# Folding a feature-by-node accumulator into node rows: matmuls that load the accumulator itself, in place of staged groups of four columns

## What was changed

The copies to `stage`, on ScalarE and GpSimd, are gone. TensorE waits itself for the last window of the layer, and then takes each of the 100 columns of nodes straight from `acc` as the stationary operand: 32 partitions x 125 elements that lie 100 elements (400 bytes) apart, against a 32 x 32 identity as the moving one. Ten columns fill 320 of the 512 elements of a PSUM bank, and VectorE adds ten columns at once, so that it makes 10 adds of 125 x 320 in place of 25 of 125 x 128. The centring goes on after each 20 columns. The loop is unrolled.

```diff
--- before.py
+++ after.py
@@ -164,8 +164,7 @@
         norm_step, var_step, var_ready, std_ready, h_ready, h_out = (
             sem(n) for n in ("norm_step", "var_step", "var_ready", "std_ready", "h_ready", "h_out"))
 
-        act_staged, pool_staged, folded, added = ([sem(f"{n}{layer}") for layer in (0, 1)] for n in (
-            "act_staged", "pool_staged", "folded", "added"))
+        folded, added = ([sem(f"{n}{layer}") for layer in (0, 1)] for n in ("folded", "added"))
         res_out = sem("res_out")
         si_scaled, feat_staged, turned, turned_copied, si_done, si_added = (
             sem(n) for n in ("si_scaled", "feat_staged", "turned", "turned_copied", "si_done", "si_added"))
@@ -206,13 +205,9 @@
 
         assert JG * D == P and G == 5 and 4 * WN == 1024
 
-        def stage_columns(op, n, k, js, staged):
-
-            for j in js:
-                col = acc[:, 0:N].rearrange("r (p j) -> r j p", p=NP)[:, bass.ds(n * JG + j, 1), :]
-                last = op(stage[j * D:(j + 1) * D, k:k + 1], col)
-            last.then_inc(staged, 1)
-
+        FB = 10
+        FC = J // FB
+        assert FC % CH == 0 and FB % (FC // CH) == 0
 
         span_ready = sem("span_ready")
         wide_free, wide_in, wide_z = ([sem(f"{n}{layer}") for layer in (0, 1)] for n in ("wide_free", "wide_in", "wide_z"))
@@ -331,7 +326,7 @@
             supertiles(sp, RING, load1)
             wide_loads(1, [(idx[:, 0, :], src_t), (ft_sb[0:2 * D, 0, :], ft), (sh_sb[:, 0].rearrange("p g c -> p (g c)"), sh_t)])
 
-            sp.wait_ge(added[1], GR)
+            sp.wait_ge(added[1], FC)
             sp.dma_start(out.rearrange("(p j) d -> p (j d)", p=NP), x_sb[:]).then_inc(res_out, 16)
             sp.wait_ge(res_out, 16)
 
@@ -378,19 +373,7 @@
                                 bass.IndirectOffsetOnAxis(ap=idx[:, 0, u:u + 1], axis=0)).then_inc(wide_z[layer], 16)
             wide_gathers(0, h0_dram, 2)
 
-            def pool_stages(layer):
-                pool.wait_ge((acc0_done, acc1_done)[layer], S)
-                with if_wide(pool):
-                    pool.wait_ge(wide_free[layer], S + 1)
-
-                def stage_share(n, k, first, g):
-                    if not first:
-                        pool.wait_ge(folded[layer], n - GU + 1)
-                        pool.nop(nofuse=True)
-                    stage_columns(pool.tensor_copy, n, k, (3,), pool_staged[layer])
-                groups(pool, stage_share)
-            pool_stages(0)
-            pool.wait_ge(folded[0], GR)
+            pool.wait_ge(folded[0], FC)
             pool.memset(prod2[:, :, :, HV + 3 * MUL:P], 0.0).then_inc(pads_set, 1)
             pool.wait_ge(pads_set, 1)
             pool.memset(acc[:], 0.0).then_inc(cleared, 1)
@@ -398,7 +381,6 @@
             pool.nop(nofuse=True)
             supertiles(pool, RING, gathers(RING, h1_dram, idx1_in, z1_in, msg1_ready, G))
             wide_gathers(1, h1_dram, 3)
-            pool_stages(1)
 
         @block.scalar
         def _(act):
@@ -431,15 +413,6 @@
             act.wait_ge(acc0_done, S)
             with if_wide(act):
                 act.wait_ge(wide_free[0], S + 1)
-
-            def act_stages(staged, folded):
-                def stage_share(n, k, first, g):
-                    if not first:
-                        act.wait_ge(folded, n - GU + 1)
-                        act.nop(nofuse=True)
-                    stage_columns(lambda to, of: nc.scalar.activation(to, of, ACT.Copy), n, k, (0, 1, 2), staged)
-                groups(act, stage_share)
-            act_stages(act_staged[0], folded[0])
 
             act.wait_ge(var_ready, 2)
             nc.scalar.activation(st_std[:], st_eps[:], ACT.Sqrt).then_inc(std_ready, 1)
@@ -502,7 +475,6 @@
                         copy_sums().then_inc(wide_copied, 1)
                 act.wait_ge(wide_free[1], S + 1)
 
-            act_stages(act_staged[1], folded[1])
 
         @block.tensor
         def _(pe):
@@ -554,14 +526,17 @@
 
             def folds(layer):
 
-                def fold(n, k, first, g):
-                    pe.wait_ge(act_staged[layer], n + 1)
-                    pe.wait_ge(pool_staged[layer], n + 1)
-                    if not first:
-                        pe.wait_ge(added[layer], n - GU + 1)
-                    pe.matmul(fold_ps[0:NP, k, 0:P], stage[:, k], id_sb[:], start=True, stop=True
-                              ).then_inc(folded[layer], 1)
-                groups(pe, fold)
+                pe.wait_ge((acc0_done, acc1_done)[layer], S)
+                with if_wide(pe):
+                    pe.wait_ge(wide_free[layer], S + 1)
+                by_column = acc[:, 0:N].rearrange("r (p j) -> r j p", p=NP)
+                for c in range(FC):
+                    if c >= GU:
+                        pe.wait_ge(added[layer], c - GU + 1)
+                    for j in range(FB):
+                        mm = pe.matmul(fold_ps[0:NP, c % GU, j * D:(j + 1) * D], by_column[:, c * FB + j, :],
+                                       id_sb[0:D, 0:D], start=True, stop=True)
+                    mm.then_inc(folded[layer], 1)
             folds(0)
 
             pe.wait_ge(si_scaled, 1)
@@ -576,7 +551,7 @@
 
                 pe.wait_ge(feat_staged, n + 1)
                 if first:
-                    pe.wait_ge(added[0], GR)
+                    pe.wait_ge(added[0], FC)
                 else:
                     pe.wait_ge(si_added, n - GU + 1)
                 pe.transpose(fold_ps[:, k, 0:NP], feat[0:NP, k], id_sb[0:NP, 0:NP]).then_inc(turned, 1)
@@ -846,17 +821,17 @@
             def group_columns(n):
                 return x_sb[:, bass.ds(n * JG * D, JG * D)]
 
-            def add_folded(layer, n, k):
-                dve.wait_ge(folded[layer], n + 1)
-                nc.vector.tensor_tensor(group_columns(n), group_columns(n), fold_ps[0:NP, k, 0:JG * D],
+            def add_folded(layer, c):
+                cols = slice(c * FB * D, (c + 1) * FB * D)
+                dve.wait_ge(folded[layer], c + 1)
+                nc.vector.tensor_tensor(x_sb[:, cols], x_sb[:, cols], fold_ps[0:NP, c % GU, 0:FB * D],
                                         ALU.add).then_inc(added[layer], 1)
 
-            def add0(n, k, first, g):
-                add_folded(0, n, k)
-                if k == GU - 1:
-
-                    centre(g * (GU * JG), GU * JG, g * 4 + 4, added[0], n + 1)
-            groups(dve, add0)
+            for c in range(FC):
+                add_folded(0, c)
+                if (c + 1) % (FC // CH) == 0:
+                    g = c // (FC // CH)
+                    centre(g * (GU * JG), GU * JG, g * 4 + 4, added[0], c + 1)
             normalise(1, 4 * (1 + CH))
 
             def add_si(n, k, first, g):
@@ -930,7 +905,8 @@
                 products(n + S, 0, 0, lambda: None)
             wide_supertiles(1, wide_messages1, acc1_done, total1_ps[1])
 
-            groups(dve, lambda n, k, first, g: add_folded(1, n, k))
+            for c in range(FC):
+                add_folded(1, c)
 
 
 def kernel(**inputs):
```

## The computation

```python
h = relu(layernorm(x))
x = x + segment_sum(h[src] * edge_weight[:, None], dst)          # layer 0
h = relu(layernorm(x))
w = (relu(edge_feat @ W1 + b1) @ W2 + b2).reshape(e, 4, 8, 8)    # layer 1: weights of each edge
m0, m1 = messages(h[src], edge_sh, w)                            # 8 scalars, 8 vectors of 3
x = x + concat(segment_sum(m0, dst), segment_sum(m1, dst)) + self_interaction(h)
```

## Baseline

| | |
|---|---|
| median of 3 runs | 10334.86 us (10310.89 to 10349.6) |
| profiled execution, its time | 10336.35 us |
| profiled execution, its span | 10334.5 us |
| granted TensorE clock, mean | 0.826 |
| busy: TensorE matmul, VectorE, ScalarE, GpSimd | 7665.0, 5205.5, 1618.6, 5383.0 us |
| layer 0's fold | about 4011 to 4045 us of the span |
| layer 1's fold | about 10287 to 10321 us of the span |

### Profiler output for the unedited kernel

One profiled execution on the slowest core, in us unless ns is written; L12 is line 12 of the kernel. 1 busy time (PEld: TensorE's weight loads), 2 busy tenths in 40 slices (PEclk: granted clock), 3 DMA queues, 4 the chain that ended last, 5 costly groups with the idle time before them and its releaser, 6 DMA issues.

```text
span 10334.5 us, 156607 instructions
## 1 busy us (share of the span) xinstructions
PE 7665.0 (74%) x43925; PEld 5323.2 (52%) x43925; DVE 5205.5 (50%) x12628; ACT 1618.6 (16%) x5210; POOL 5383.0 (52%) x5686
## 2 busy tenths in 40 slices
PE   5888888888888886666676667776777676667776
PEld 3444444444444443555555555555565555555555
DVE  5555555555555554445444444454445444444554
ACT  1111111111111112111111111111111111111112
POOL 5565655655655664444444444444444444444443
PEclk9999999999999997777777777777777777777777
DMA  2111111111111111111111111111111111111110
GB/s 53 22 22 22 22 21 22 22 22 22 22 22 22 22 22 21 17 18 18 18 18 17 18 18 18 18 18 18 18 18 18 18 18 17 18 18 18 18 18 19
DMA packets 696251, 208.89 MB, mean 20 GB/s; under 512 B 483587, under 2 KB 694099, under 8 KB 695729
## 3 DMA queue, kind: packets, MB, share of 16 engines
q0 software_dynamic: 180000, 92.52, 7.1%
q1 hardware_dynamic: 516232, 116.15, 5.9%
HBM read 202.95 MB, written 5.12 MB: 20 GB/s over the span
## 4 chain that ended last, share of the span: by engine, by line
another core or an unknown queue 39%; PE 29%; issue 20%; DVE 6%; ACT 4%; DVEq 2%; ACTq 0%; DMA 0%; SPq 0%
PE w_ps L521 12%; PE w_ps L596 9%; ACT hid L471 2%; PE sc_ps L605 2%; DVEq L749 2%; PE w_ps L531 2%; PE sc_ps L602 2%; ACT hid L470 1%; PE hp_ps L589 1%; DVE onehot L743 1%; DVE z L782 1%; DVE p L778 1%; PE w_ps L611 1%; DVE group_hot L774 0%
## 5 line engine op out<-in xcount | busy, mean ns | idle before, releaser
L359 POOL DMA_INDIRECT z<-h_table,idx x5625 | 5336.7, 949 | 4814.6 <-DVE prod L909 2362.2
L521 PE MATMUL w_ps<-stage,prod 128*128 128x416 bf16 x15000 | 3009.1, 355 | 737.9 <-issue 471.9
L596 PE MATMUL w_ps<-w_sb,hid 128*128 128x256 f32 x6250 | 2314.7, 517 | 1214.5 <-ACT hid L471 1214.4
L754 DVE TENSOR_TENSOR acc<-acc,w_ps 32x32 f32 x1250 | 220.2, 176 | 4790.0 <-remote 4079.2
L521 PEld LDWEIGHTS w_ps<-stage,prod 128*128 128x128 bf16 x15000 | 1469.3, 101 | 2075.7 <-issue 1030.2
L596 PEld LDWEIGHTS w_ps<-w_sb,hid 128*128 128x128 f32 x6250 | 1463.3, 254 | 1561.4 <-ACT hid L471 1313.7
L427 ACT ACTIVATE z<-z,ew_sb 128x32 f32<-128x32 f32 x3125 | 741.9, 309 | 3189.1 <-DVE z L782 2654.6
L605 PE MATMUL sc_ps<-onehot,prod 128*128 128x32 f32 x6250 | 918.1, 290 | 238.8 <-issue 237.7
L470 ACT ACTIVATE hid<-hp_ps,b_sb 64x320 f32<-64x320 f32 x625 | 326.3, 522 | 4170.1 <-remote 2435.5
L602 PEld LDWEIGHTS sc_ps<-onehot,prod 128*128 128x128 f32 x6250 | 888.9, 210 | 135.5 <-issue 54.4
L605 PEld LDWEIGHTS sc_ps<-onehot,prod 128*128 128x128 f32 x6250 | 857.8, 211 | 179.8 <-issue 178.2
(11 more groups left out here) (63 smaller groups left out, 3270.3 us busy)
## 6 DMA issues: line engine op xcount, KB each, us to landing
z<-h_table,idx POOLq DMA_INDIRECT x5625
ft_sb<-in_ft SPq DMA_DIRECT2D x625, 80.0 KB
feat<-key_table SPq DMA_DIRECT2D x625, 64.0 KB
idx<-in_src_t SPq DMA_DIRECT2D x1250, 2.5 KB
ew_sb<-in_ew_t SPq DMA_DIRECT2D x625, 2.5 KB
sh_sb<-in_sh_t SPq DMA_DIRECT2D x625, 10.0 KB
h_table<-big SPq DMA_DIRECT2D x10, 312.5 KB
x_sb<-in_x SPq DMA_DIRECT2D x1, 1562.5 KB
```

The costliest lines, as they stand in the source:

```text
L359: pool.indirect_dma_start(z[:, r, u, :], None, rows, bass.IndirectOffsetOnAxis(ap=idx[:, r, u:u + 1], axis=0)).then_inc(z_in[r], 16)
L521: mm = pe.matmul(fold_ps[:, k, 0:NC * D], pick[k][:, blk, :], parts[:, t, :, blk, :], start=(blk == 0 and t == 0), stop=(blk == GB - 1 and ...
L596: mm = pe.matmul(wts_ps[q][:, u, :], hid[:, q, u * P:(u + 1) * P], w2_sb[:], start=True, stop=True)
```

## Measured

The kernel needs nearly the same time, 0.26% more.

The kernel with the change took 10375.61 us, the kernel before 10345.35 us (medians of 42 runs each); the ratio is 1.0026, with a 95% interval of 1.0014 to 1.0039. That is 14 to 40 us slower, and the two medians lie 30 us apart. The profiled execution took 10375.54 us, its span is 10373.4 us, and its mean granted clock 0.827 (0.826 before).

A forecast was written before the change was run, and what follows sets the result against it. The prediction took TensorE's strided loads to bound both folds: 45 us plus 0.5 for the last add, against 34, is 11 us more per fold, 22 in all, 10357 us, stated as 10355, range 10305 to 10390.

The forecast's parts named there:

- That the folds lie wholly on the path: Both layers' folds, about 34 us each: each waits for its last window, and everything after waits for the fold.
- The price of a load: In each fold, a strided weight load takes 0.22 us, 0.12 of it for stride; a call 0.45, a fold 45.
- That the clock rises in dense work: In the folds, the clock starts low and rises after some 6 us: 13 calls at 0.42 us, 87 at 0.208.
- the other side: In both folds, stride costs TensorE nothing and the clock rises: 24 us each, kernel 10315 us; held somewhat less likely.
- VectorE, and the clearing of the accumulator: In the folds, VectorE keeps up with TensorE; the accumulator's clearing and its wait stay; no size given.
- its own sum, 10357: Whole kernel: 11 us more per fold, 22 in all, gives 10357 us; the prediction stated 10355.

## Afterwards

### Why the prediction was right, and where it was not

**The main cause.** The change put 200 weight loads per fold, each of 125 elements 400 bytes apart, in place of ScalarE's 75 copies, which had taken 32.8 us. These loads run at 0.230 us each, so a fold's TensorE work takes 46.0 us, and from the last window to the last add it takes 47.6 and 47.8 us in place of 35.1 and 34.8: 25 us in the two folds of a kernel of 10345, and the ratio measured 1.0026 (1.0014 to 1.0039). Two things each hold a fold above the staged one by itself. One is the stride: with the matmul widened to 128 rows and 128 moving columns the clock rose, and a strided fold still took 46.2 us, but with adjacent elements 24.2. The other is the low clock: at the 0.50 that the changed kernel really had, a fold with adjacent elements and nothing else changed still took 42.2 us, so that there the stride adds only 3.8. (The runs with adjacent elements load the wrong nodes and serve for timing alone.)

**That the folds lie wholly on the path: right.** The prediction let each fold wait for the last window and everything after it wait for the fold. The loss seen in the two folds of the traces, 25 us, is near the 30 us between the medians and inside the interval of 14 to 40 us.

**The price of a load: right in its number, by luck in its form.** The prediction took what ScalarE pays for the same stride, 422 ns against 306, added the 0.12 us to a load of 0.104 us, its price at full clock, and came to 0.45 us a column and 45 us a fold. Measured: 0.460 and 46.0. At full clock the two parts are there: 0.11 us adjacent, 0.23 strided. At the clock that the fold really had, 0.50, a load of adjacent elements already takes 0.211 us and the stride adds 0.019; the same sum made at that clock would have given 0.33 us a load and 66 us a fold. The stride's cost acts in these runs not as an addition but as a floor: 0.230 us at either clock. That TensorE pays for the stride at full clock just what ScalarE pays, 0.12 us, no run explains. The Trainium skill, "SBUF — State Buffer", in the note on cachelines under "Door 1: The DMA port swizzle", states that an access that crosses to a new 16-byte line pays a penalty, so that float32 strides beyond 4 elements are not free; the 46.2 against 24.2 us agree, with a stride of 100 elements. It gives no size for the penalty, and does not say that it hides behind a low clock. The Trainium skill, "TensorE: Matmul & The Clock Gate", section "LDWEIGHTS", gives P / 1.2 ns for P columns, 104 ns for 125, and says that the number of rows does not matter. The trace agrees for adjacent elements at full clock (0.11 us), and on the rows (42.2 us for a fold with 32 rows as with 128); at a clock of 0.50 adjacent loads take 0.211 us, twice that figure, and the strided loads take 2.2 times that figure at either clock.

**That the clock rises in dense work: wrong.** The prediction read from the stretch after layer 0's fold, where it rose after 6 us, that it would rise in the fold too, and built the other side on it: with free strides 13 columns at half clock and 87 at full, 24 us a fold, 10315 us in all. In both folds of the changed kernel's trace the clock stayed at 0.50 for 46 us, with TensorE fully busy. Where it was brought to 1.00 ahead of the fold, it fell back 3 to 4 us into it. With adjacent elements and nothing else changed, a fold therefore took 42.2 us, not 24: 8 us more than the 34 us of the staged one by its matmuls alone. The step that failed is the use of a clock seen in one kind of work (matmuls of 125 or 128 rows and 125 or 128 moving columns) for another (32 and 32). It did not hurt the predicted time, because the stride's floor is above the half-clock load; it did make the faster side look nearer than it was. A fold shorter than the staged one came only where both the stride and the low clock were gone, with adjacent elements and matmuls of 128 rows and 128 moving columns: 25.5 and 26.1 us from the last window to the last add, against 35.1 and 34.8.

**VectorE, and the clearing of the accumulator: right.** VectorE waited 31.6 us for TensorE in layer 0's fold and never set its pace; ten adds of 125 x 320 took 4.9 us. The small operation of the last centring, beside GpSimd's clearing, took 9.5 us after the change and 9.3 before.

**The number.** 22 us were forecast and 25 seen in the folds. Of the 21 us from the forecast of 10355 to 10375.61, 3 are these, 10 are the base (the forecast started at 10334.86, the median of 3 runs, and the median of 42 is 10345.35) and 2 the rounding of its own sum, 10357. No run says what the last 5 are; they are small beside the width of the interval, 14 to 40 us.

### What to carry to other kernels

A copy that only gathers a strided operand for TensorE can be worth keeping: it pays for the stride once per element, in an engine that is free, while a float32 matmul loads its stationary operand twice and pays the floor each time. Before moving work to TensorE, read the granted clock of the very stretch, and ask for each candidate cost whether it is an addition or a floor under which another cost already lies; here both the stride and the clock were floors, and taking away either alone left the fold slower than before (46.2 us at the higher clock, 42.2 us without the stride, against 34). Here, feeding the array directly shortened the fold only when both went.

### What the runs showed of the hardware

- A float32 weight load of 125 elements 400 bytes apart takes 0.23 us at a granted clock of 0.50 and of 1.00 alike; of adjacent elements 0.211 us at 0.50 and 0.11 us at 1.00. At 0.50 it is the same with 32 rows and with 128.
- TensorE fully busy is not the same as a high clock. In folds of this kernel the clock stayed at 0.50 for 42 to 46 us with 32 rows x 32 moving columns, with 128 x 32, and with 32 x 128, though TensorE had no gap; with 128 x 128 it rose some 4 to 5 us into the fold, with strided and adjacent loads alike, and stayed at 1.00. Brought to 1.00 ahead of a fold of 32 x 32, it fell back 3 to 4 us into it. Why it differs between these folds is not shown by any run.
